# Bilinear feature interaction with a three-layer tower on one core: pair weights loaded in smaller transfers through two DMA queues

**Profile.** The page is one execution under the profiler, slowest core; times in us unless marked ns, Lnnn a source line. Parts: engine busy times, 40 slices in busy tenths (PEclk is TensorE's granted clock), DMA queues, the critical chain, the costliest instruction groups (busy, mean ns, idle before and its releaser), DMA issues.

```text
span 426.9 us, 9631 instructions
## 1 busy us (share of the span) xinstructions
PE 382.8 (90%) x2912; PEld 220.4 (52%) x2912; DVE 331.9 (78%) x360; ACT 324.5 (76%) x2626; POOL 282.3 (66%) x336
## 2 busy tenths in 40 slices
PE   0234899999989999999989999999989999999997
PEld 0113345454554656455655656455655656455656
DVE  1022999999988767999889767999889767999831
ACT  1000499999993999999953999999953999995731
POOL 5777777777774777667777877787777876063200
PEclk9999999999999999999999999999999999999999
DMA  4777893111110111101111111111111010000000
GB/s 119 147 169 158 198 262 83 29 26 30 26 29 12 24 29 27 28 12 24 22 29 29 20 26 30 26 20 25 21 30 27 20 28 15 2 2 1 2 2 0
DMA packets 13637, 19.29 MB, mean 45 GB/s; under 512 B 5584, under 2 KB 6928, under 8 KB 13584
## 3 DMA queue, kind: packets, MB, share of 16 engines
q1 hardware_dynamic: 5392, 10.27, 10.3%
q0 software_dynamic: 8192, 8.40, 9.8%
HBM read 18.65 MB, written 0.00 MB: 44 GB/s over the span
## 4 chain that ended last, share of the span: by engine, by line
PE 73%; ACT 9%; DVE 6%; POOL 5%; issue 4%; DMA 2%; DVEq 0%
PE bil L633 29%; PE bil L618 16%; PE z_ps L653 15%; ACT rows_prod L443 9%; POOL gathered L384 5%; PE side_ps L680 5%; PE side_ps L685 3%; DVE prod L526 2%; PE bil L601 2%; DMA gathered<-in_tbl,ids_sb 1%; PE bil L716 1%; DVE rows_prod L517 1%; PE z_ps L670 1%; PE bil L740 1%; DVE prod L533 1%
## 5 line engine op out<-in xcount | busy, mean ns | idle before, releaser
L443 ACT ACTIVATE rows_prod<-rows_prod 128x64 f32<-128x64 f32 x1296 | 309.6, 244 | 70.7 <-DVE rows_prod L517 70.5
L384 POOL DMA_INDIRECT gathered<-in_tbl,ids_sb x256 | 242.4, 947 | 79.4 <-issue 75.1
L443 ACT ACTIVATION_READ_ACCUMULATOR rows_prod<-rows_prod 128x1 f32 x1296 | 246.8, 190 | 0.0
L526 DVE TENSOR_TENSOR prod<-bil,emb 128x1024 f32<-128x1024 f32 x128 | 153.0, 1217 | 38.1 <-PE bil L633 37.7
L633 PE MATMUL bil<-emb,k_sb 64*128 64x256 f32 x1280 | 167.4, 393 | 6.9 <-DVE emb L505 5.3
L633 PEld LDWEIGHTS bil<-emb,k_sb 64*128 64x128 f32 x1280 | 119.9, 190 | 73.2 <-issue 29.3
L517 DVE TENSOR_TENSOR rows_prod<-bil,gathered 128x1024 f32<-128x1024 f32 x96 | 114.5, 1215 | 2.9 <-PE bil L618 2.6
L618 PE MATMUL bil<-k_sb,emb 64*128 64x512 f32 x384 | 96.4, 602 | 0.0
L653 PE MATMUL z_ps<-prod,sel_sb 128*32 128x512 f32 x576 | 82.5, 602 | 0.0
L402 POOL TENSOR_TENSOR rows_prod<-rows_prod 128x512 f32<-128x512 f32 (+4 forms) x60 | 36.4, 607 | 42.9 <-DVE rows_prod L517 39.0
L618 PEld LDWEIGHTS bil<-k_sb,emb 64*128 64x128 f32 x384 | 34.4, 187 | 23.7 <-DVE prod L526 12.5
(11 more groups left out here) (33 smaller groups left out, 80.4 us busy)
## 6 DMA issues: line engine op xcount, KB each, us to landing
k_sb<-in_k_blocks SPq DMA_DIRECT2D x24, 256.0 KB, 4.9
gathered<-in_tbl,ids_sb POOLq DMA_INDIRECT x256, 2.5
k_sb<-in_k_blocks SPq DMA_DIRECT2D x8, 192.0 KB, 5.8
inner<-in_dense_rows SPq DMA_DIRECT2D x64, 1.0 KB
w_sb<-in_w SPq DMA_DIRECT2D x1, 1024.0 KB
k_sb<-in_k_blocks SPq DMA_DIRECT2D x8, 64.0 KB, 4.6
w_sb<-in_w SPq DMA_DIRECT2D x1, 512.0 KB
ids_sb<-in_ids SPq DMA_DIRECT2D x1, 128.0 KB, 2.1
```

Source lines behind the costliest of these rows:

```text
L384: pool.indirect_dma_start(gathered[:, q % 2, t, field * EMBED:(field + 1) * EMBED], None, tables[field], bass.IndirectOffsetOnAxis(ap=ids_ ...
L443: last = act.activation(row, row, ACT.Copy, accum_out=z_rows[:, t, half, col:col + 1])
L526: dve.tensor_tensor(out, x_y[:, :, :], both.to_broadcast([P, 2, BANK]), ALU.mult)\
```

**Starting point.**

| what | us |
|---|---|
| time, median of 3 runs | 429.36 (429.11 to 429.49) |
| span of the profiled execution, first to last instruction (its own time is not listed apart from it) | 426.9 |
| TensorE busy | 382.8 (90%) |
| VectorE busy | 331.9 (78%) |
| ScalarE busy | 324.5 (76%) |
| TensorE idle ahead of the transposes, for gathered rows | 33.8 |

**Reference program.**

```python
e = jnp.stack([tbl_0[ids[:, 0]], ..., tbl_31[ids[:, 31]]], axis=1)      # 1024 x 32 x 64
z = jnp.einsum('bne,hne,bnh->bn', e[:, ROW_IDX], kernel, e[:, COL_IDX])  # 1024 x 496
h = jnp.concatenate([z, dense_ctx], axis=1)                              # 1024 x 512
h = jnp.maximum(h @ W_top1 + b_top1, 0.0)                                # 512 x 512
h = jnp.maximum(h @ W_top2 + b_top2, 0.0)                                # 512 x 256
y = h @ W_top3                                                           # 256 x 1
```

**Change tried.** The pair weights go in transfers of four blocks (128 KB, rows of 2 KB) where they went in eight (256 KB, rows of 4 KB). SyncE's queue carries the half for the lower partitions, ScalarE's queue the half for the upper ones. ScalarE issues all its transfers at the start of its program, with no wait. SyncE places the dense rows of quad k (4 to 7) of the first chunk just ahead of its weights of that quad; a placing waits until the group that holds the inner unit of quad k-4 is reduced, and its queue's later transfers stand behind it. These rows were placed behind all loads before. TensorE waits for both halves' semaphores.

The rest of the diff turns constants into lists by chunk (units, groups, places of GpSimd's and VectorE's sums) that hold the same order and the same sizes as before; it is cut here.

```diff
-K_DMA = 8
+K_DMA = 4
+K_FREE = 4
...
+K_PIECES = [[(first, min(first + K_DMA, 2 * (k + 1) * (k + 1))) for first in range(2 * k * k, 2 * (k + 1) * (k + 1), K_DMA)]
+            for k in range(QUADS)]
...
         @block.sync
...
             def load_k(k):
-                for first in range(2 * k * k, 2 * (k + 1) * (k + 1), K_DMA):
-                    last = min(first + K_DMA, 2 * (k + 1) * (k + 1))
-                    for s in range(2):
-                        sp.dma_start(k_sb[s * EMBED:(s + 1) * EMBED, first:last, :].rearrange("p n h -> p (n h)"),
-                                     k_blocks[:, (s * 2 * NPART + first) * P:(s * 2 * NPART + last) * P])\
-                          .then_inc(k_loaded[k], 16)
+                for first, last in K_PIECES[k]:
+                    sp.dma_start(k_sb[0:EMBED, first:last, :].rearrange("p n h -> p (n h)"),
+                                 k_blocks[:, first * P:last * P]).then_inc(k_loaded[k], 16)
...
                 if n < IN_RING:
                     sp.wait_ge(inner_cleared, 1)
                 else:
-                    sp.wait_ge(batch_reduced, inner_batch(n - IN_RING) + 1)
+                    sp.wait_ge(group_reduced, inner_group(n - IN_RING) + 1)
...
             for n in range(IN_RING):
                 place_dense(n)
-            for k in range(1, 4):
-                load_k(k)
-            for k in range(4, QUADS):
-                sp.wait_ge(emb_kept, k - 3)
+            for k in range(1, QUADS):
+                if k >= IN_RING:
+                    place_dense(k)
+                if k >= K_FREE:
+                    sp.wait_ge(emb_kept, k - K_FREE + 1)
                 load_k(k)
...
-            for n in range(IN_RING, NQUAD):
+            for n in range(QUADS, NQUAD):
                 place_dense(n)
...
         @block.scalar
         def _(act):
+            def load_k(k):
+                for first, last in K_PIECES[k]:
+                    act.dma_start(k_sb[EMBED:P, first:last, :].rearrange("p n h -> p (n h)"),
+                                  k_blocks[:, (2 * NPART + first) * P:(2 * NPART + last) * P])\
+                       .then_inc(k_loaded_below[k], 16)
...
+            for k in range(QUADS):
+                load_k(k)
             for u in range(NUNIT):
...
                     if q == 0:
-                        pe.wait_ge(k_loaded[k], 32 * -(-(4 * k + 2) // K_DMA))
+                        pe.wait_ge(k_loaded[k], 16 * len(K_PIECES[k]))
+                        pe.wait_ge(k_loaded_below[k], 16 * len(K_PIECES[k]))
```

More of the change, by code:

```diff
@@ L16 @@
 HIDDEN1, HIDDEN2 = 512, 256
[L17 to L20, removed]
 COUPLES = FIELDS // 2
 QUADS = FIELDS // 4
-NQUAD = CHUNKS * QUADS
 MT1, MT2 = HIDDEN1 // P, HIDDEN2 // P
 BANK = 512
+HALF = BANK // 2
 GROUPS = 4
+CHUNK_TILES = [2, 2, 2, 2]
+CHUNKS = len(CHUNK_TILES)
+TILES = sum(CHUNK_TILES)
+FIRST_TILE = [sum(CHUNK_TILES[:q]) for q in range(CHUNKS)]
+CHUNK_OF = [q for q in range(CHUNKS) for _ in range(CHUNK_TILES[q])]
+ROWS = [P * tiles for tiles in CHUNK_TILES]
+NQUAD = CHUNKS * QUADS
 def part_list():
@@ L41, with field_pairs @@
 NPART = len(PARTS)
-ORDER = ["", "ff", "bbbb", "fbffbf", "bbfbbbfb", "fffbffbfbb", "fbbffffbffbf", "bfffbffbfbffff"]
+OWN = [[n for n in range(NPART) if PARTS[n][0] == k] for k in range(QUADS)]
+BATCH_PAIRS = [0, 0, 2, 1, 3, 2, 2, 2]
+FIRSTS = [[OWN[k][1 + m * k + x] for x in range(0, k - 1, 2) for m in range(2)][:BATCH_PAIRS[k]] for k in range(QUADS)]
+FIRST_PARTS = [n for firsts in FIRSTS for n in firsts]
+def field_pairs(k):
+    parts = [n for n in OWN[k][1:] if n not in FIRST_PARTS and n - 1 not in FIRST_PARTS]
+    pairs, left = [], []
+    for n in parts:
+        if n + 1 in parts and PARTS[n + 1][1] == PARTS[n][1] and PARTS[n][2] % 4 == 0:
+            pairs.append((n, n + 1))
+        elif not any(n in pair for pair in pairs):
+            left.append(n)
+    pairs += [(left[i], left[i + 1]) for i in range(0, len(left), 2)]
+    return sorted(pairs)
@@ L50, in unit_list @@
+FIELD_PAIRS = [field_pairs(k) for k in range(QUADS)]
+SLOTTED = [n for k in range(QUADS) for n in [OWN[k][0]] + [n for pair in FIELD_PAIRS[k] for n in pair]]
+NS = len(SLOTTED)
+ORDERS = ['i0 i1 f1 f1 i2 b2 b2 b2 b2 i3 f3 b3 f3 f3 b3 f3 i4 b4 b4 f4 b4 b4 b4 f4 b4 i5 f5 f5 f5 b5 f5 f5 b5 f5 b5 b5 '
[7 rows of a table added]
 def unit_list():
     units = []
[L52 to L59, removed]
+    for q in range(CHUNKS):
+        halves = CHUNK_TILES[q] == 1
+        waiting = {}
+        for k in range(QUADS):
+            waiting["i", k] = [((OWN[k][0],), 0)]
+            waiting["f", k] = [(pair, 0) for pair in FIELD_PAIRS[k]] if halves \
+                else [((n,), 0) for pair in FIELD_PAIRS[k] for n in pair]
+            waiting["b", k] = [((n, n + 1), t) for n in FIRSTS[k] for t in range(CHUNK_TILES[q])]
+        for word in ORDERS[q].split():
+            parts, t = waiting[word[0], int(word[1])].pop(0)
+            units.append((q, {"i": "inner", "f": "fields", "b": "batch"}[word[0]], int(word[1]), parts, t))
+        assert not any(waiting.values())
@@ L80 @@
+SUM_INDEX = {u: a for a, u in enumerate(SUMMED)}
+BATCH_INDEX = {u: v for v, u in enumerate(BATCHED)}
+VECTOR_SUMS = {0: 5, 11: 27, 18: 46}
+POOL_SUMS = {24: 102, 39: 135, 42: 145, 48: 173, 63: 205, 66: 214, 72: 240, 80: 252, 86: 264, 89: 268, 91: 275, 94: 284}
 assert not set(VECTOR_SUMS) & set(POOL_SUMS)
@@ L83 @@
 BIL_RING, PROD_RING, ROWS_RING, IN_RING = 3, 8, 5, 4
[L85 to L89, removed]
+ZROWS_RING = 1
+GATHER_RING, GATHER_SETS = 4, 3
+SUM_GROUPS = [[4, 2, 4, 2, 2, 2, 2, 2, 2, 2, 2, 2, 2, 2, 4, 2, 2], [4, 2, 4, 2, 2, 2, 2, 2, 2, 2, 2, 2, 2, 2, 4, 2, 2],
+ [4, 2, 4, 2, 2, 2, 2, 2, 2, 2, 2, 2, 2, 2, 4, 2, 2], [4, 2, 4, 2, 2, 2, 2, 2, 2, 2, 2, 2, 2, 2, 4, 2, 2]]
 REDUCE_LAG = 3
+GROUP_LAGS = {}
+HEAD_UNITS = [[9, 14, 25, 57], [9, 14, 25, 57], [9, 14, 25, 57]]
+TRANSPOSE_LEAD = 2
+K_FREE = 4
 SUM_LAG = 2
@@ L123, in scalar_sums_before, with batched_before, gathers_before, slots_of @@
     return v - vector_sums_before(v) - pool_sums_before(v)
[L126 to L147, removed]
+def batched_before(u):
+    return sum(1 for x in BATCHED if x < u)
+def gathers_before(q):
+    return FIELDS * FIRST_TILE[q]
+def slots_of(u):
+    _, kind, _, parts, _ = UNITS[u]
+    if kind == "inner":
+        a = SLOTTED.index(parts[0])
+        return [2 * a, 2 * a + 1]
+    return [2 * SLOTTED.index(n) + s for n in parts for s in range(2)]
+def slot_row(slot):
+    s = slot % 64
+    return slot // 64, 32 * (s % 4) + 2 * (s // 4)
+GROUP_UNITS = []
+GROUP_CHUNK = []
+GROUP_PHASE = []
+for _q in range(CHUNKS):
+    _own = [u for u in SUMMED if UNITS[u][0] == _q]
+    assert sum(SUM_GROUPS[_q]) == len(_own)
+    for _n in SUM_GROUPS[_q]:
+        _group, _own = _own[:_n], _own[_n:]
+        _banks = {slot_row(slot)[0] for u in _group for slot in slots_of(u)}
+        assert len(_banks) == 1, (_q, _n)
+        GROUP_UNITS.append(_group)
+        GROUP_CHUNK.append(_q)
+        GROUP_PHASE.append(_banks.pop())
+NGROUP = len(GROUP_UNITS)
+GROUP_OF = {u: b for b in range(NGROUP) for u in GROUP_UNITS[b]}
+LAST_GROUP = {(GROUP_CHUNK[b], GROUP_PHASE[b]): b for b in range(NGROUP)}
+FIRST_GROUP = {(GROUP_CHUNK[b], GROUP_PHASE[b]): b for b in reversed(range(NGROUP))}
+GROUP_AT = [GROUP_UNITS[b][-1] + GROUP_LAGS.get(b, REDUCE_LAG) for b in range(NGROUP)]
+assert GROUP_AT == sorted(GROUP_AT)
+REDUCED_AT = {u: [b for b in range(NGROUP) if GROUP_AT[b] == u] for u in range(NUNIT)}
+WRITES = {}
+for _u in SUMMED:
+    for _slot in slots_of(_u):
+        _bank, _row = slot_row(_slot)
+        WRITES.setdefault((UNITS[_u][0], _bank, _row // 32), []).append(_slot)
 def block_list():
@@ L409, in fold_rows @@
                 while first < 16:
-                    half, col = batch_place(part, first)
+                    half, col = batch_place(parts[0], first)
                     count = min(16 - first, LEFT - (col - (32 - LEFT)) % 32)
-                    last = pool.tensor_tensor(z_rows[:, t, half, col:col + count].unsqueeze(2),
+                    last = pool.tensor_tensor(z_rows[:, q % ZROWS_RING, t, half, col:col + count].unsqueeze(2),
                                               rows[:, first:first + count, 0:1], rows[:, first:first + count, 1:2],
@@ L418, in _ @@
             pool.wait_ge(ids_loaded, 16)
[L419 to L423, removed]
+            for q in range(CHUNKS):
+                for k in range(QUADS):
+                    for f in range(4):
+                        for t in range(CHUNK_TILES[q]):
+                            for v in POOL_SUMS:
+                                if POOL_SUMS[v] == gathers_before(q) + (4 * k + f) * CHUNK_TILES[q] + t:
+                                    fold_rows(v)
+                            if k == 0 and f == 0:
+                                tile = FIRST_TILE[q] + t
+                                if tile >= GATHER_RING:
```

(145 more changed lines are left out.)

277 lines of the change are left out of this document (123 added, 154 removed), and 7 rows, old and new, of the table ORDERS.

**Outcome.** Change in run time: -0.82%.

The changed kernel takes 425.94 us (median, 425.42 to 426.88) against 429.28 us; the ratio is 0.9918, with a 95% interval of 0.9896 to 0.9939. It is faster, by about twice what was forecast.

The account below looks back on a forecast made before the run. The prediction took TensorE to be bound at the start by the gathers, with the end moving with quad 4's landing. Its one term, a gain of 1.6 us, gave 429.4 - 1.6 = 427.8 us, between 425.9 and 429.9.

Parts of the forecast that it names:

- the first chunk is bound by the gathers, and that the end moves with the start of quad 4: Start of the kernel: TensorE idles 7.04, 2.01 and 0.69 us for quads 2, 3 and 4; the end follows quad 4's landing.
- from quad 4 on the chain of waits is nearly all TensorE: Behind quad 4, at 57.84 us: TensorE no longer waits for gathers and makes up nearly all the chain; no size given.
- the early weights, 5.2 MB, are through near 27 us: Front loads: about 5.2 MB at 220 GB/s end near 27 us, so quad 2 lands near 34.5 instead of 38.3 us.
- The reductions: First near 42 us, freeing SyncE's quads 4 and 5, quad 3 landing at 45 to 47; second near 51 to 53.
- the last term, the gain at quad 4: Quad 4's last gather: no gain if loads of quads 6 and 7 delay it, else 2 to 3 us; 1.6 us taken.
- What the forecast put at nothing is quad 5: Quad 5's gather: no wait was forecast, as TensorE was said not to wait for gathers behind quad 4.
- The rival, slower early gathers and then quad 4 hit as hard as before: Two weight queues slow early gathers, quads 6 and 7 hit quad 4's: 1 us later, about 430.4 us; slower had chance 0.14.

**Why the time fell, and why by more than predicted.**

The main cause is that the gathers for which TensorE waits, the last of the eight of each quad, no longer meet DMA engines that are full of weights. Before, the last gathers of quads 2, 3 and 4 landed some 6 us after their issue; in the changed kernel those quads start 2.5 to 3.1 us after it, and so 3.67, 3.36 and 3.10 us earlier than before. Two parts of the change do this, the smaller transfers and the held-back loads. (Gains in us are worked out from the ratios to the kernel before.)

The first part is the rate at which SyncE hands weights to the DMA engines. SyncE issues one transfer in 0.60 us. With 256 KB in each, that is some 437 GB/s, more than the 220 to 240 GB/s that the engines carried, so they were full (share 1.05 to 1.09) when those gathers went out. With 128 KB it is 218 GB/s; the engines are busy for about 0.8 of the time, and such a gather lands in 3 to 4.5 us. Halving the transfers alone, with order and queue as before, took 2.1 us off (ratio 0.9952). Keeping the 256 KB and slowing the issue to 205 GB/s with two tiny DMAs behind each transfer gave the same (0.9953), so it is the rate and not the length of the rows.

The second part is where the loads lie. With the dense rows ahead, SyncE's loads of quads 4 to 7 wait for a reduction, and no weights move when the last gathers of quads 2 and 3 go out: the share was 0.14 at 32 to 34 us and 0.18 at 42 to 44 us, and 1.05 in both before. With small transfers and one queue this adds the rest: ratio 0.9917, 1.5 us more than small transfers alone. By itself, with large transfers, it made the kernel 3.0 us slower, since the loads then filled the engines when quad 4 was gathered, and its last gather took 7.24 us. In the changed kernel, with its two queues, the gain needs both parts: with transfers of 256 KB it took 429.06 us, as quad 5's last gather then took 6.65 us, and with the dense rows put back behind all loads 430.17 us.

The second queue, the most visible part of the change, is worth nothing here: without it the time was 425.55 us against 425.94 us, with ratios of 0.9917 and 0.9918. At the front, where both queues carry weights, the engines were full even with 128 KB in each transfer (share 1.05 from 10 to 20 us), and quad 1 started 0.62 us later than before, off the path to the end. The Trainium skill, page "DMA: Bandwidth & Descriptors", section "Issuing engines are not separate DMA queues", says that DMAs issued by several engines run on the same 16 DMA engines, and that several issuers save only the sequencer's time. These runs agree. The same section calls that time usually small beside the transfer; here its 0.60 us for 128 KB is what limits the supply, and that limit is what helps.

The prediction, step by step:

- That the first chunk is bound by the gathers, and that the end moves with the start of quad 4, held in size: quad 4 started 3.10 us earlier, and the span fell by 3.3 us. It is no rule: with 256 KB transfers in the changed kernel quad 4 started as early and nothing was gained.
- That from quad 4 on the chain of waits is nearly all TensorE was a misreading. Before, the chain runs from quad 2's last gather to 38.32 us of ScalarE's sums (the row below), and on to VectorE, which waited for them for 0.29 us at 86.92 us. In the changed kernel the sums began 3.24 us earlier, at 45.27 us, that wait is gone, and the chain follows the gathers to quad 5. As both paths moved by about as much, the misreading cost the forecast little.

```profile
48.51 38.32 ACT rows_prod L443 x320
```

- That the early weights, 5.2 MB, are through near 27 us held (the DMA share falls to 0.45 at 28 to 30 us), and with it quad 2 near 34.5 us (34.67). But the second queue got the credit for it. With small transfers, dense rows ahead and one queue, where the first weights of quads 1 to 3 had all been issued by 17.3 us, quad 2 started at 34.45 us.
- The reductions were put at about 42 and at 51 to 53 us and came at 41.76 and 51.66 (the 6.4 us behind quad 2 that the forecast carried over were 7.09 us; from 34.5 us its own sum gives 40.9 and not 42); quad 3, put at 45 to 47 us, came at 45.29.
- The step that failed is the size of the last term, the gain at quad 4. The forecast weighed loads of quads 6 and 7 that hold quad 4's last gather up as before, with no gain left, against loads that come late or in smaller rows, with a landing 2 to 3 us earlier, and took 1.6 us; it was 3.10. What the runs showed in its place: the loads come late enough. The gather left at 52.18 us and the first weights of quad 6 at 53.35 us, and with 256 KB transfers quad 4 started just as early, at 54.76 us. The trace of before could have settled this: its second reduction began 6.37 us behind the start of quad 3 and took 1.06 us, so that with quad 3 at 45 us, the earliest that was forecast, the loads cannot start before 52.4 us.
- What the forecast put at nothing is quad 5, for which TensorE did not wait before. There the size of the transfers decides: with 128 KB the new wait was 0.37 us, and with 256 KB it was 2.76 us and the whole gain was gone. Dividing the bytes of a transfer by its issue time, which shows the rate, was left out.
- The rival, slower early gathers and then quad 4 hit as hard as before, was half right: quad 1 did start 0.62 us later than before; with one queue, small transfers and dense rows ahead it started at 24.58 instead of 28.32 us. But quad 2 waited for its own gather, so this was not on the path, and quad 4 was not hit.

What remains open: the part of the 1.5 us that is due to the clock. With small transfers alone the clock was 0.50 for some 3 us behind the wait for quad 3, which cost about 1.0 us (from quad 3 to quad 4 it took 9.51 us without a wait, against 8.50 us of work in the changed kernel). With 256 KB transfers issued more slowly, which took as long, the clock stayed at 1.00 there, but quad 4 waited 1.66 us for its gather. How much of the 1.5 us is the clock and how much the late gathers stays open.

**What to carry to other kernels.**

Where latency-critical gathers share the DMA engines with bulk loads, divide the bytes of a bulk transfer by the time its engine needs to issue one: here a supply above what the engines carried filled them, and the gathers landed late (6 us for 2.4). Smaller transfers, or a slower issuer, cost nothing here, as TensorE waited for no weights, and bulk that can wait goes behind the critical gather, not ahead of it. Follow the held-back loads to the gathers that they meet next, too. Test the parts of such a change one by one: the second queue was worth nothing, and the held-back loads cost 3.0 us by themselves and gained 1.5 us with the small transfers.

**What the runs showed of the hardware.**

- The same GB/s can mean full or free engines. With 256 KB transfers 222 GB/s came with a share of 1.05, with 128 KB ones 224 GB/s with 0.80, both between 32 and 34 us. The supply worked out from the issues was 437 GB/s in one and 218 GB/s in the other, so that in the first a backlog can build up; the depth of the queues is in no trace. The last gather landed in 6.3 us in one, in 3.2 us in the other.
- Idle time of TensorE in front of a late gather can be paid twice. With the dense rows ahead as the only change, behind a wait of 5.94 us, the granted clock was 0.50, which is 1.2 GHz, from 59 to 65 us, and 2.7 us were lost beside the wait (from quad 4 to quad 5 it took 14.06 us, against 11.39 us before). In the changed kernel with 256 KB transfers, behind a wait of 2.76 us, it was 0.50 again and cost 1.2 us (from quad 5 to quad 6 it took 15.57 us, against 14.39 us before). Not every wait shows this: before, behind the 7.04 us ahead of quad 2, the profile has the clock at 1.00, although the eight transposes there took 0.69 us, as they did at 0.50, and 0.46 us at quads 3 and 4; why is open. In the changed kernel the clock stayed at 1.00 from 0 to 76 us. The Trainium skill, page "TensorE: Matmul & The Clock Gate", section "Part 1: The HAM clock gate", says that the throttled state is the default and that activity releases it. The traces agree on the release, the clock coming back once the matmuls ran on (1.00 again from 66 us); that the throttled state is the default no run here shows, as the clock reads 1.00 from the start, with TensorE idle for 18 us.
